# Attention in a three-stage block: all matmuls over 64 rows, two accumulators, and score groups of two, two and one key tile

### Which function is being tuned?

```python
# hidden_states [4, 4096, 1024] after the first feed-forward block and a layer norm; H = 16 heads of 64
q, k, v = heads(h @ Wq), heads(h @ Wk), heads(h @ Wv)
scores = einsum('bhqd,bhkd->bhqk', q, k) + bias      # bias[h, q, k] = table[bucket(k - q), h]
attn = softmax(scores, axis=-1)
out = einsum('bhqk,bhkd->bhqd', attn, v)
x = x + transpose(out) @ Wo
# then: x = x + 0.5 * ffn(layernorm(x)), with int8-like and ternary quantized matmuls and a convolution
```

### Which lines change?

Every matmul of the weighing is cut into two of 64 keys each (upper and lower half of the array), which go into two accumulators in two banks; VectorE adds the two at the end of a pass. So that there is a bank for the second accumulator, the ring of scores shrinks from six banks to five, and the key tiles go in groups of two, two and one. Band tiles are put into the groups of one where that is possible, and are spread over the pass instead of lying at its end. The weighing lags one or two groups further behind the exponential; VectorE's reciprocal is cut in two halves between which a band may be added. The buffer of exponentials holds ten tiles instead of eight. A group of tiles that needs two exponentials, one with and one without bias, no longer occurs where a single can take the odd tile.

```diff
@@ -1218,14 +1218,14 @@
         NB = len(QB)
         NBH = NB * H
         AOW = 1025
-        sc = [ph.ps(f"sc{i}", [128, 1024], F32) for i in range(3)]
-        av = ph.ps("av", [128, 512], F32)
+        sc = ph.ps("sc", [128, 5 * 512], F32)
+        av = [ph.ps(f"av{i}", [128, 512], F32) for i in range(2)]
         po = ph.ps("po", [128, 512], F32)
         po16 = po.ap().bitcast(F16)
         kd = [ph.sb(f"kd{i}", [128, S // 2], BF16) for i in range(2)]
         qd = [ph.sb(f"qd{i}", [128, 412], BF16) for i in range(2)]
         strip = [ph.sb(f"strip{i}", [128, BX], F32) for i in range(2)]
-        et = [ph.sb(f"et{i}", [128, 2 * QW], BF16) for i in range(4)]
+        et = ph.sb("et", [128, 10 * QW], BF16)
         avs, rr = ph.sb("avs", [128, QW], F32), ph.sb("rr", [128, QW], F32)
...
+        def zones(q0, qw):
...
+            return left, [k for k in range(NKT) if k not in left and k not in right], right
+        def plan(j, phase):
+            sizes, n = [], 0
+            while n < NKT:
+                sizes.append(min(1 if (phase + len(sizes)) % 3 == 2 else 2, NKT - n))
+                n += sizes[-1]
+            ones = [i for i, z in enumerate(sizes) if z == 1]
+            kept = {0: 5, 1: 4}.get(phase)
+            for_band = [i for i in ones if i != kept][:len(band)]
+            late = [i for i in range(len(sizes)) if sizes[i] == 2][-1:]
+            out = [None] * len(sizes)
+            band = list(band)
+            for i in for_band:
+                out[i] = [band.pop(0)]
+            in_band = {i: 0 for i in for_band}
+            assert len(band) <= len(late)
+            for i in late[:len(band)]:
+                b = band.pop(0)
+                r = [k for k in right if k % 2 != b % 2][-1]
+                right.remove(r)
+                out[i] = [b, r]
+                in_band[i] = 0
+            free = [i for i in range(len(sizes)) if out[i] is None and sizes[i] == 1]
+            pairs = [i for i in range(len(sizes)) if out[i] is None and sizes[i] == 2]
...
+                return z.pop(0)
+            for i in sorted(free + pairs):
+                if sizes[i] == 1:
+                    z = left if len(left) % 2 else right
+                    odd = sum(k % 2 for k in z)
+                    p = 1 if 2 * odd > len(z) else 0
+                    out[i] = [next(k for k in z if k % 2 == p)]
+                    z.remove(out[i][0])
+                else:
+                    e = draw(0)
+                    out[i] = [e, draw(1 - e % 2)]
+            assert sorted(k for o in out for k in o) == list(range(NKT))
+            far_left = zones(*QB[j])[0]
+            return [(o, i in in_band, [k in far_left for k in o]) for i, o in enumerate(out)]
+        groups, first = [], [0]
+        for b in range(NBH):
+            groups += [(b, t) + g for t, g in enumerate(plan(b // H, len(groups) % 3))]
+            first.append(len(groups))
+        NG = len(groups)
+        def bank(g, i):
+            return 2 * (g % 3) + i
+        def place(g):
+            return QW * (bank(g, 0) + 5 * (g // 3 % 2))
 
         bands, exps = [0], [0]
-        for n, (b, t) in enumerate(seq):
-            bands.append(bands[-1] + (plans[b // H][t][1] is not None))
-            exps.append(exps[-1] + 1 + split(n))
+        for b, t, tiles, in_band, is_left in groups:
+            bands.append(bands[-1] + in_band)
+            exps.append(exps[-1] + len(set(is_left)))
 
...
-        SLOTS = [2, 4, 6, 8, 10, 12, 13, 14]
+        SLOTS = {2: (0, 1), 6: (2, 3), 11: (4, 5), 15: (6, 7)}
+        TURNS = {11: (0, 1, 2, 3), 15: (4, 5, 6, 7)}
+        CATCH = 8
...
+                def collect(b):
+                    qw = QB[b // H][1]
+                    vector.wait_ge(avd.h, avd.at(first[b + 1]))
+                    vector.tensor_copy(avs[:, 0:qw], av[0][:, 0:qw]).then_inc(avc.h, avc.up())
+                    vector.wait_ge(avc.h, avc.n)
+                    vector.tensor_tensor(avs[:, 0:qw], avs[:, 0:qw], av[1][:, 0:qw], AL.add
+                                         ).then_inc(avc.h, avc.up())
+                def invert(b, half):
+                    qw = QB[b // H][1]
+                    num, den = (0, 64) if b % H % 2 == 0 else (64, 0)
+                    lo, hi = (0, qw // 2) if half == 0 else (qw // 2, qw)
+                    vector.wait_ge(avc.h, avc.at(2 * b + 2))
+                    vector.reciprocal(rr[num:num + 64, lo:hi], avs[den:den + 64, lo:hi]
+                                      ).then_inc(rrd.h, rrd.up())
+                def scale(b):
                     j, h = divmod(b, H)
-                    qw = QB[j][1]
-                    num, den = (0, 64) if h % 2 == 0 else (64, 0)
-                    vector.wait_ge(avd.h, avd.at(NT * (b + 1)))
-                    vector.tensor_copy(avs[:, 0:qw], av[:, 0:qw]).then_inc(avc.h, avc.up())
-                    vector.wait_ge(avc.h, avc.n)
-                    vector.reciprocal(rr[num:num + 64, 0:qw], avs[den:den + 64, 0:qw]
-                                      ).then_inc(rrd.h, rrd.up())
-                    vector.wait_ge(rrd.h, rrd.n)
+                    num = 64 * (h % 2)
+                    vector.wait_ge(rrd.h, rrd.at(2 * b + 2))
                     for q, c, k in pieces(j):
                         a = AOW * (h // 2) + c
                         vector.tensor_tensor(ao[num:num + 64, a:a + k],
                                              avs[num:num + 64, q:q + k],
                                              rr[num:num + 64, q:q + k],
                                              AL.mult).then_inc(aod.h, aod.up())
+                def add_band(g):
+                    b, t, tiles, _, _ = groups[g]
+                    q0, qw = QB[b // H]
+                    rA = 128 * tiles[0] + 1 - cfg.BMAX
+                    a = max(q0, rA) - q0
+                    c = 512 * bank(g, 0)
+                    vector.wait_ge(scd.h, scd.at(g + 1))
+                    vector.tensor_tensor(sc[:, c + a:c + qw], sc[:, c + a:c + qw],
+                                         strip[b % 2][:, q0 + a - rA:q0 + qw - rA],
+                                         AL.add).then_inc(bandd.h, bandd.up())
 
...
+                ready_strip(0)
+                vector.wait_ge(stripd.h, stripd.at(1))
                 for b in range(NBH):
-                    j, h = divmod(b, H)
-                    q0, qw = QB[j]
-                    before(b)
+                    todo = [g for g in range(first[b], first[b + 1]) if groups[g][3]]
+                    while todo and todo[0] <= first[b] + 3:
+                        add_band(todo.pop(0))
+                    early(b)
                     if b:
-                        normalize(b - 1)
-                    after(b)
-                    if j == 0:
-                        ready_strip(h)
-                        if 1 <= b <= ND:
-                            cast_wo(b - 1)
-                        vector.wait_ge(stripd.h, stripd.at(h + 1))
-                    else:
-                        vector.wait_ge(bld[b % 2].h, bld[b % 2].at(16 * (b // 2 + 1)))
-                    for t in range(NT):
-                        pair, in_band, _ = plans[j][t]
-                        if in_band is None:
-                            continue
-                        n = NT * b + t
-                        rA = 128 * pair[in_band] + 1 - cfg.BMAX
-                        a = max(q0, rA) - q0
-                        vector.wait_ge(scd.h, scd.at(n + 1))
-                        x = sc[n % 3][:, 512 * in_band + a:512 * in_band + qw]
-                        vector.tensor_tensor(x, x, strip[b % 2][:, q0 + a - rA:q0 + qw - rA],
-                                             AL.add).then_inc(bandd.h, bandd.up())
-                before(NBH)
-                normalize(NBH - 1)
-                tails = [(xz, sc[0], 1, tl[2], 16), (xr[0], sc[1], 128, xl[0], 16 * (ND // 2 + 7)),
-                         (xr[1], sc[2], 128, xl[1], 16 * (ND // 2 + 7)),
-                         (x15, sc[0], 128, tl[0], 16), (x16, sc[1], 128, tl[1], 16)]
+                        collect(b - 1)
+                        for k in range(2):
+                            if todo:
+                                add_band(todo.pop(0))
+                            invert(b - 1, k)
+                        if todo:
+                            add_band(todo.pop(0))
+                        scale(b - 1)
+                    if 1 <= b <= ND:
+                        cast_wo(b - 1)
+                    if todo:
+                        add_band(todo.pop(0))
+                    late(b)
+                    while todo:
+                        add_band(todo.pop(0))
+                    next_strip(b)
...
-                def scores(n):
-                    b, t = seq[n]
-                    qw = QB[b // H][1]
-                    pair = plans[b // H][t][0]
-                    s = b % 2
+                def scores(g):
+                    b, t, tiles, _, _ = groups[g]
```

(148 more changed lines are left out.)

17 lines of the change are left out of this document (6 added, 11 removed).

### What does the profiler show before the change?

The page is one execution under the profiler, slowest core; times in us unless marked ns, Lnnn a source line. Parts: engine busy times, 40 slices in busy tenths (PEclk is TensorE's granted clock), DMA queues, the critical chain, the costliest instruction groups (busy, mean ns, idle before and its releaser), DMA issues. The chain is left out here.

```text
span 3303.4 us, 55786 instructions; the slowest of 8 cores (3279.2 to 3303.4 us)
## 1 busy us (share of the span) xinstructions
PE 2845.4 (86%) x14456; PEld 1151.5 (35%) x14456; DVE 2219.7 (67%) x3415; ACT 2324.1 (70%) x3147; POOL 749.0 (23%) x891
## 2 busy tenths in 40 slices
PE   0266899999997997699978999999999998799998
PEld 0034343443443443344422222222222224544443
DVE  4678999989987893232124555566665556999893
ACT  1789767667666562433467999999999995776672
POOL 0011534434434220000011111111111111454220
PEclk9988999999999999799988999999999999999999
DMA  6610121121111102733234333333333332001101
GB/s 181 207 61 20 33 65 46 39 68 49 39 40 44 52 26 76 243 93 99 63 90 123 106 99 99 92 96 99 90 97 104 90 96 92 27 33 39 58 26 64
DMA packets 135516, 261.45 MB, mean 79 GB/s; under 512 B 29096, under 2 KB 63016, under 8 KB 135210
## 3 DMA queue, kind: packets, MB, share of 16 engines
q1 hardware_dynamic: 135210, 257.88, 27.0%
HBM read 202.65 MB, written 55.17 MB: 78 GB/s over the span
## 5 line engine op out<-in xcount | busy, mean ns | idle before, releaser
L1697 ACT ACTIVATE p3et<-p3sc 128x820 bf16<-128x820 f32 (+1 forms) x1056 | 819.0, 890 | 73.3 <-PE p3sc L1591 34.0
L1605 PE MATMUL p3av<-p3et,p3vx 128*128 128x410 bf16 (+1 forms) x2560 | 673.2, 345 | 41.2 <-DVE p3avs L1435 31.6
L645 PE MATMUL f1psA<-T,f1big 128*128 128x512 fp8e4 x2048 | 489.9, 381 | 8.6 <-ACT f1big L848 6.8
L1591 PE MATMUL p3sc<-p3qd,p3kd 64*128 64x410 bf16 (+1 forms) x2560 | 449.8, 347 | 33.5 <-DMA p3qd<-qscr 29.1
L839 ACT ACTIVATE f1cv<-f1H,cbsb,cwsb 128x512 f32<-128x512 f32 x256 | 207.7, 811 | 253.0 <-DVE f1H L534 245.6
L899 POOL COPY f1small<-f1H 128x2 f32<-128x2 f32 x224 | 230.2, 1028 | 639.2 <-DVE f1H L534 436.3
L1546 DVE TENSOR_TENSOR p3sc<-p3sc,p3strip 128x410 f32<-128x410 f32 (+17 forms) x432 | 201.7, 467 | 251.3 <-PE p3sc L1591 231.1
L1724 POOL COPY p3vx<-V 128x2048 bf16<-128x2048 bf16 x80 | 151.3, 1892 | 845.9 <-PE p3av L1605 845.8
L1591 PEld LDWEIGHTS p3sc<-p3qd,p3kd 64*128 64x128 bf16 x2560 | 126.0, 92 | 480.0 <-issue 480.0
L645 PEld LDWEIGHTS f1psA<-T,f1big 128*128 128x128 f16 x2048 | 191.6, 97 | 258.4 <-issue 46.5
L1605 PEld LDWEIGHTS p3av<-p3et,p3vx 128*128 128x128 bf16 x2560 | 164.6, 97 | 263.9 <-issue 241.0
(11 more groups left out here) (193 smaller groups left out, 4173.3 us busy)
## 6 DMA issues: line engine op xcount, KB each, us to landing
p3kd<-kscr SPq DMA_DIRECT2D x160, 256.0 KB, 4.2
f1big<-w SPq DMA_DIRECT2D x64, 512.0 KB, 6.3
p3strip<-sscr SPq DMA_DIRECT2D x64, 359.0 KB, 4.8
f1big<-x SPq DMA_DIRECT2D x64, 256.0 KB, 4.4
x1s<-f1big SPq DMA_DIRECT2D x64, 256.0 KB, 2.5
p2in<-x1s SPq DMA_DIRECT2D x32, 512.0 KB, 4.5
f1xin<-x SPq DMA_DIRECT2D x31, 512.0 KB
kscr<-p2st SPq DMA_DIRECT2D x64, 128.0 KB, 2.4
```

What stands on the lines that cost most here:

```text
L645: ins = tensor.matmul(ps, yq[:, 512 * c + 128 * k:512 * c + 128 * (k + 1)], T2[:, 1024 * c + 512 * h:1024 * c + 512 * (h + 1)], start=Fals ...
L1591: ins = tensor.matmul(sc[n % 3][:, 512 * i:512 * i + qw], kd[s][p:p + 64, c:c + 128], qd[s][p:p + 64, 0:qw], start=True, stop=True)
L1605: ins = tensor.matmul(av[:, 0:qw], vx[b % 2][:, 128 * kt:128 * (kt + 1)], et[n % 4][:, QW * i:QW * i + qw], start=(t == 0 and i == 0), sto ...
L1697: scalar.activation(dst, src, AF.Exp).then_inc(expd.h, expd.up())
```

### How long did it take before?

| what | value |
| --- | --- |
| median of 3 executions | 3305.92 us (3301.02 to 3307.17) |
| profiled execution, slowest core | 3304.98 us |
| its span in the trace | 3303.4 us |
| spans of the eight cores | 3279.2 to 3303.4 us |
| granted TensorE clock, mean of a core | 0.967 to 0.97 of full speed |
| attention: first score matmul, start of the last exponential | 1674.7 us, 2748.2 us |
| busy in 2000 to 2100 us: TensorE, ScalarE, VectorE | 95.74, 93.41, 61.32 us |
| granted clock in 1700 to 1750 us, in 2000 to 2100 us | 0.80, 1.00 |
| exponential of a pair of tiles, mean duration | 890 ns |
| the same with a bias, mean duration | 988 ns |
| reciprocal of the denominators, mean duration | 2710 ns |

### What happened to the run time?

Slower: a run takes 1.8% more time than it did.

| | before | changed |
| --- | --- | --- |
| median | 3307.42 us | 3368.39 us |
| profiled execution, span of its slowest core | 3303.4 us | 3365.0 us |
| attention: start of the first and of the last exponential | 1676.6 and 2748.2 us | 1677.9 and 2806.9 us |
| a pass without output projection (mean of four, below) | 12.40 us | 13.20 us |

The change makes the kernel slower: the ratio to before is 1.0176, with a 95% interval of 1.0144 to 1.0209. The span grew by 61.6 us, and the attention stage by 57.4 of them (1129.0 instead of 1071.6 us).

A forecast was written before the change was run, and what follows sets the result against it. TensorE was taken to bound the attention stage, and after the change to wait for ScalarE: 80 x 12.5 + 20 = 1020 us instead of 1073.5, a gain of 54 us, rest untouched. Forecast 3252 us, range 3222 to 3296.

The forecast's parts named there:

- the waits of ScalarE: Attention stage: waits for VectorE's bands put at 0.3 us a pass, loads and low clock of first passes about 20 us.
- TensorE's step of 0.52 us instead of 0.73: Attention stage: weighing halves side by side cut a step from 0.73 to 0.52 us, 8.3 us per pass.
- ScalarE's own pace a little slower by the groups of one: Attention stage: pairs and singles take 12.0 us a pass against 11.7, biases add about 0.25; about 17 us over 80 passes.
- In the attention stage TensorE sets the pace: Attention stage before the change: TensorE bounds it at 13.4 us per pass (1073.5 us / 80), ScalarE close behind.
- The named danger, a low clock for much of the stage: Attention stage: idle TensorE gets the lower clock, step about 1.04 us, half the stage so, near 3370 us; slower: chance 0.10.

### Why was the prediction wrong?

The forecast was 3252 us, a gain of 54 us; the measured time is 3368 us, a loss of 61 us or 1.8%. One term of the sum failed, the waits of ScalarE, and one premise was only half true.

The main cause, outright: to make room for the second accumulator the change takes one of six banks from the ring of scores and fills the five with groups of two, two and one key tile, most bands in the groups of one. After that, TensorE and VectorE come late to the bands. The ring leaves a band 1.34 us from the end of the exponential that frees the bank to the one that needs the new scores, and the way over scores and a full band takes 1.32 us with every engine free, so anything ahead in a queue makes ScalarE wait, and ScalarE sets the pace. A ring of six banks leaves no more, 1.31 us; but there a bank pair comes free every 0.73 us, for a step of TensorE of 0.52. In the changed kernel the bank of a single comes free about 0.4 us after those of the pair before it (0.73 + 0.51 - 0.86), and the collection of two accumulators holds up TensorE's queue at each change of pass. Of the 368 bands behind the first 16 passes 208 had their scores begun more than 0.2 us after the bank came free, and VectorE came more than 0.2 us after the scores to 88, in 62 cases from a half reciprocal and in 20 from the collection. ScalarE stopped at 218 of the bands, for 0.2 us in the median, and one of the two delays stood before 216 of these.

Six runs bear this out. With the band add cut to 8 columns (0.17 instead of up to 0.59 us) the changed kernel gained about 43 us (ratio to before 1.0047 instead of 1.0176), the kernel before only 10 (0.9971, interval to 1.0017). With only the second accumulator's addition cut to 8 columns the changed kernel gained about 20 us (ratio 1.0114). With both cut the changed kernel took 3301 and 3306 us, the time of the kernel before. And with the same 64-row weighing and the same collection, but six banks and pairs (the output projection within the passes left out), a pass took 12.28 us, against 12.40 before and 13.20 with the change in passes that have no projection either, and of 368 bands 1 had its scores begun as late as that. With 128-row weighing into one accumulator in the changed kernel it took 3420 us. So the halves are not to blame, and the delays lie on the bands' way and at the collection. How much is due to the groups of one, how much to the bands' new places and how much to the later weighing, no run tells.

Point by point:

- **TensorE's step of 0.52 us instead of 0.73: right.** In the run with six banks, scores start 0.52 us apart, and each half of the array takes up a 64-row matmul every 0.17 us. The 0.2 us saved are about 0.1 us for each of the two changes per step between 64 and 128 rows. The Trainium skill, "TensorEngine Tiling (Array Packing)", Key Properties, says that a change of tiling mode drains TensorE and that different tiles work in parallel. The trace agrees: the weighing starts 0.28 us after the scores where the mode changes and 0.17 us after them where it does not.
- **ScalarE's own pace a little slower by the groups of one: right.** 17 us were forecast. The starts in the two traces give 959.0 and 973.2 us, 14 us more.
- **"In the attention stage TensorE sets the pace": half true.** The forecast divided the stage by 80 to get 13.4 us per pass. But passes without output projection took 12.40 us already, of which ScalarE's own pace is 12.0 (959.0 / 80). TensorE set the pace in the passes with a projection or its transposes (12.8 to 14.1 us); in the 64 passes behind the first 16, 62 of ScalarE's 68 us of waits lay in and right behind these. So a faster TensorE had at most 113 us of ScalarE's waits to win in the whole stage, and 0.4 us in a pass without projection.
- **Waits of ScalarE put at 0.3 us a pass and 20 us for the first passes, 44 us in all: wrong, and this is the step that failed.** They were 156 us, and 113 before. With 44 in place of 156 the stage would have taken 973 + 44 = 1017 us, and 1020 were forecast, so no other term was far off. Both parts of the term were too small. In the first 16 passes the waits were 55 us instead of 20, and they were 45 already before the change. In the other 64 they were 101 us, 1.6 a pass instead of 0.3. The 0.3 us had no row behind it. It could have been worked out that nothing is left over: 1.34 us for a way of 1.32. The worst place is the change of pass. There two groups of one follow each other in every second pass, which leaves 2 x 0.392 us less the tail, about 0.6 us, for the next scores. The scores of the first group of a pass began 0.57 and 0.65 us (medians of the two kinds of pass) after their bank came free instead of 0.15, and ScalarE waited 0.48 us for it in the median.
- **The second accumulator: not counted.** Two VectorE instructions of 0.58 us stand before the first weighing of a pass instead of one, and scores stand behind that weighing in TensorE's queue. Cutting the second to 8 columns gained 20 us.
- **The named danger, a low clock for much of the stage: not what happened.** The granted clock was at the lower level (1.2 GHz of 2.4) for 85 us of the stage instead of 40. Behind the first 16 passes it never fell before the change, and ten times with it, for 37 us in all. Shortly before each of these TensorE had stood idle for 0.3 to 3.0 us at a time, as it also had where the clock stayed (102 times in all). 19 us of ScalarE's waits lie in or right behind these stretches, nearly all for weighings (17 us). It is a part of the loss; that it follows from the other waits is likely, but no run shows it. The time named for this danger, near 3370 us, is next to the measured 3368 by chance. It does not follow from its own figures either: 40 passes of 16 x 1.04 = 16.6 us instead of 12.5 would add 166 us to the forecast, about 3420.

A smaller part is a matter of order. The change moved the scaling of a finished row tile (VectorE, 1024 columns) ahead of the collection, where it meets GpSimd's copy of the values in four passes. These took 16.4 to 17.3 us, about 3 us longer than other passes with projection, some 12 us in all. This part is read from the trace; no run took it away by itself.

### What carries over to other kernels?

Before taking a buffer from a ring, write down the loop that runs through it (release, refill, every engine in between, handovers) and compare it with the time that the pacing engine needs for the other entries, for the smallest entries and at the seams of the loop, too. Add what each engine's queue holds ahead of the refill. Here the loop left 1.34 us for a way of 1.32, no less than the ring of six banks had; but with uneven groups the banks came free at uneven distances, and TensorE and VectorE, whose programs run in order, were often at something else. A TensorE that was 0.2 us faster per step did not buy that back. Take the pace of an engine from passes that hold nothing but the loop, not from an average over the stage, and look there for how much the second-slowest engine leaves to be won.

### What did the runs show of the hardware?

VectorE's scaling of a row tile into 16 bits took 0.75 us in eight of the twelve passes that have it in the changed kernel and 1.95 to 2.09 us in the other four, and these are the four in which GpSimd's copy of 1.89 us had begun before it. In the kernel before, no such copy overlapped it, and all twelve took 0.74 to 0.75 us. Source view of that instruction in the changed kernel, its durations in ns (minimum, median, maximum), and one case in the timeline:

```profile
L1557 DVE TENSOR_SCALAR p3q<-p3xr,p3small x12: 752/754/2093, 1993.5 to 2796.3; 128x1024 f16<-128x1024 f32 x12
```

```profile
2503.63 1.95 DVE L1557 TENSOR_SCALAR p3q<-p3xr,p3small 128x1024 f16<-128x1024 f32 x1 [0.31 <-DVE p3small L1550]
2505.50 0.57 DVE L1476 COPY p3avs<-p3av 128x410 f32<-128x410 f32 x1
...
2507.41 1.43 ACT L1782 ACTIVATE p3et<-p3sc 128x410 bf16<-128x410 f32 x2 [2.33 <-DVE p3sc L1507]
```

GpSimd's copy ran from 2503.14 to 2505.03, and the scaling ended at 2505.58, 0.55 us after it, as in all four cases. Where the scaling had begun first (seven cases), it was the copy that took longer, 1.98 to 2.05 us. ScalarE stood idle for 2.33 us behind the case shown. The Trainium skill, "SBUF — State Buffer", under "SBUF: two separate sides", has a rule for this: VectorE and GpSimd share one pair of ports, and when an instruction of VectorE uses that pair too, whichever engine starts first holds it for its whole instruction, and the other waits. The trace agrees in that only the later of the two was prolonged. The scaling ended 0.55 us after the copy, though, sooner than the 0.75 us that it takes alone.
